# Batch attention with 128-query score tiles, joined half maxima and four batches summed on TensorE

## The chip, the cores and the metric

The kernel runs on one core of a Trainium2 chip. A core has five engines that work from their own queues in program order and meet at semaphores: TensorE (matmuls; its weight loads have a row of their own, PEld, in the profile), VectorE (DVE), ScalarE (ACT), GpSimd (POOL) and SyncE (SP, here the queue of the transfers). The metric is the device time of one launch in microseconds, lower is better.

## The reference, cut to what matters

The program is a stack of layers on 16 batches of 512 tokens with 128 features: a mixture of experts, an attention with 16 heads of 8 features, the mixture again, a dense layer, an attention along the sequence, a dense layer. The change touches the first attention alone. Its softmax runs over the batch (axis 1 of `scores`, whose axes are head, batch, query, key):

```python
Q = (x @ Wq.T + bq).reshape(B, S, H, dk)      # K and V alike; B, S, H, dk = 16, 512, 16, 8
scores = jnp.einsum('bqhd,bkhd->hbqk', Q, K)
attn = jax.nn.softmax(scores, axis=1)         # over the batch
heads = jnp.einsum('hbqk,bkhd->bqhd', attn, V).reshape(B, S, dm)
return heads @ Wo.T + bo
```

## The kernel before

The stage is `batch_attention` (L938 to L1217). It walks through 64 steps (`STEPS`): 16 heads times 4 pieces of 128 queries. Each step has 4 pairs, one for each piece `c` of 128 keys (`PIECES`), so there are 256 pairs. A pair handles all 16 batches: its scores are a tile of 128 keys (partitions) by 16 batches by 128 queries. Since that tile is twice what one buffer holds, a pair is cut into two units of 64 queries (`HALF`, `UNITS = 8` for a step). Three PSUM buffers `score0..2` of two banks each take the units in turn.

For a unit, TensorE makes 16 matmuls of 64 columns (L1065). VectorE takes the maximum over the 16 batches into `top` (L1129). TensorE subtracts it from the scores in PSUM with two matmuls against minus the identity (`shift`, L1075). ScalarE takes the exponential into `e` (L1178). For a pair, VectorE then sums `e` over the 16 batches into `total` (`add_up`, L1136), ScalarE makes the inverse as exp(-ln(total)) (`invert`, L1167 and L1170), GpSimd multiplies all of `e` by it in place (L1205), and TensorE multiplies by the values (`values_of`, 16 f32 matmuls, L1088) into the bank `heads`, which collects the four pairs of a step. ScalarE copies it out once for each step (`copy_heads`, L1160).

`e` has four buffers (`BUFS`), and the values of a pair come three pairs late (`LAG`). The order on each engine is written out in its `step` function and kept as written: on TensorE, for each pair, the two shifts, the two units of scores of the next pair, then the values of pair p-3; on VectorE the two maxima, then the sum of pair p-1; on ScalarE the two exponentials, the inverse of pair p-1, and after a step's last pair the copy of the heads of the step before. The values of a step's first pair (in the fourth pair, `c == LAG`) wait for that copy (`copied`, L1085). GpSimd also copies the values' slices for a new head (L1202), four small copies for each 16 pairs.

Lines of the mixture stage that are named further down: L471 and L473 are VectorE operations of 128x128 f32 with two inputs in SBUF, and L635 is a two-input operation of GpSimd.

## Time and profile before

| | us |
|---|---|
| median of 3 runs (3232.32 to 3238.24) | 3234.35 |
| the profiled execution's own time | 3239.15 |
| its span, first to last instruction | 3237.4 |
| busy in the span: TensorE, VectorE | 2651.7, 2665.5 |
| busy in the span: GpSimd, ScalarE | 2118.4, 1809.7 |
| first and last maximum of the stage start at | 844.0, 1988.1 |

The profile gives each instruction's engine, line, output and inputs, start and duration. The durations of neighbours on an engine can overlap a little, so a rate is best read from start to start. The granted clock is TensorE's, as a share of its higher level of 2.4 GHz. The times in the window queries count from the span's start.

### The profile page before, as it was taken

Reading aid. Unit: us, or ns where it says so; the run is one execution under the profiler, and the core shown is the slowest. Engines: PE = TensorE matmul, PEld = TensorE weight load, DVE = VectorE, ACT = ScalarE, POOL = GpSimd, SP = SyncE. Lnnn points to the kernel's source line nnn. Section 1 sums busy time; section 2 is a strip of 40 time slices with the busy share of each in tenths; the row PEclk is TensorE's granted clock in tenths of the full one; section 3 lists DMA queues with packets and bytes.
Section 4 is the critical chain, followed back from the end, with each engine's and each line's share of the span. In section 5 each row is a group of like instructions: output and inputs, shape, how many; then the busy total and the mean of one; then the engine's idle time right before and its main releaser. Section 6 shows DMA issues by size and latency. Waiting matters only on the chain. (4 is left out here: it accounts for less than half of the span.)

```text
span 3237.4 us, 77949 instructions
## 1 busy us (share of the span) xinstructions
PE 2651.7 (82%) x25776; PEld 2025.0 (63%) x25776; DVE 2665.5 (82%) x4396; ACT 1809.7 (56%) x3079; POOL 2118.4 (65%) x1318
## 2 busy tenths in 40 slices
PE   4989888977577777777777775698988898989989
PEld 3767666765455555555555554476766676768867
DVE  5777777768899999999999996577787786757766
ACT  4555555546466656566565654355555554656655
POOL 2555555546699999999999997455555554742246
PEclk9999999998799999999999998899999999989999
DMA  3000000015311111111111111000000000000001
GB/s 109 1 1 1 1 1 1 0 53 116 71 31 35 37 34 31 33 29 33 29 36 38 33 31 72 40 1 1 1 1 1 1 1 1 0 1 0 0 14 39
DMA packets 85625, 77.44 MB, mean 24 GB/s; under 512 B 62832, under 2 KB 71408, under 8 KB 83952
## 3 DMA queue, kind: packets, MB, share of 16 engines
q1 hardware_dynamic: 83360, 71.35, 8.1%
q10 hardware_dynamic: 2128, 4.62, 0.4%
q8 instruction: 42, 0.69, 0.1%
q14 instruction: 95, 0.78, 0.1%
HBM read 50.76 MB, written 25.17 MB: 23 GB/s over the span
## 5 line engine op out<-in xcount | busy, mean ns | idle before, releaser
L1205 POOL TENSOR_TENSOR heads_e<-heads_e,heads_inverse 128x2048 f32<-128x2048 f32 x256 | 1048.4, 4102 | 96.6 <-ACT heads_inverse L1170 91.5
L1178 ACT ACTIVATE heads_e<-heads_score 128x1024 f32<-128x1024 f32 x512 | 511.2, 1024 | 385.6 <-PE heads_score L1075 372.1
L1129 DVE TENSOR_REDUCE heads_top<-heads_score 128x64 fp32r<-128x1024 f32 x512 | 600.3, 1214 | 12.0 <-PE heads_score L1065 12.0
L1136 DVE TENSOR_REDUCE heads_total<-heads_e 128x128 f32<-128x2048 f32 x256 | 582.5, 2276 | 0.0
L635 POOL TENSOR_TENSOR moeb_h_low<-moeb_h,moeb_h_high 128x512 fp32r<-128x512 f32 x256 | 332.8, 1300 | 271.4 <-ACT moeb_h_high L581 271.1
L635 POOL TENSOR_TENSOR moea_h_low<-moea_h,moea_h_high 128x512 fp32r<-128x512 f32 x256 | 332.7, 1300 | 271.1 <-ACT moea_h_high L581 271.0
L1075 PE MATMUL heads_score<-heads_top,heads_minus 128*128 128x512 f32 x1024 | 364.3, 450 | 132.8 <-DVE heads_top L1129 126.7
L1088 PE MATMUL heads_heads<-heads_e,heads_values 128*32 128x128 f32 x8192 | 290.8, 281 | 115.5 <-ACT heads_heads_out L1160 112.4
L1075 PEld LDWEIGHTS heads_score<-heads_top,heads_minus 128*128 128x128 f32 x1024 | 160.6, 191 | 284.4 <-DVE heads_top L1129 265.1
L1065 PEld LDWEIGHTS heads_score<-heads_queries,heads_keys 128*128 128x128 bf16 x8192 | 266.4, 100 | 113.2 <-issue 74.6
L1065 PE MATMUL heads_score<-heads_queries,heads_keys 128*128 128x64 bf16 x8192 | 304.6, 196 | 32.9 <-DMA heads_queries<-thirds_q 18.7
L1088 PEld LDWEIGHTS heads_heads<-heads_e,heads_values 128*32 128x32 f32 x8192 | 220.7, 109 | 132.7 <-issue 83.7
L698 DVE TENSOR_TENSOR moeb_product<-moeb_gated,moeb_share 128x512 f32<-128x512 f32 x256 | 175.2, 684 | 125.8 <-ACT moeb_gated L608 112.3
L698 DVE TENSOR_TENSOR moea_product<-moea_gated,moea_share 128x512 f32<-128x512 f32 x256 | 175.2, 684 | 124.8 <-ACT moea_gated L608 113.4
L581 ACT ACTIVATE moeb_h_high<-moeb_h 128x512 fp32r<-128x512 f32 x256 | 160.6, 627 | 166.8 <-DVE moeb_h L703 165.9
L581 ACT ACTIVATE moea_h_high<-moea_h 128x512 fp32r<-128x512 f32 x256 | 160.6, 627 | 166.2 <-DVE moea_h L703 165.3
L608 ACT ACTIVATE moea_gated<-moea_gate 128x512 f32<-128x512 f32 x256 | 151.3, 591 | 137.9 <-PE moea_gate L256 137.7
L608 ACT ACTIVATE moeb_gated<-moeb_gate 128x512 f32<-128x512 f32 x256 | 151.3, 591 | 137.8 <-PE moeb_gate L256 137.6
L703 DVE TENSOR_TENSOR moeb_h<-moeb_product,moeb_up 128x512 f32<-128x512 f32 x256 | 175.9, 687 | 9.9
L703 DVE TENSOR_TENSOR moea_h<-moea_product,moea_up 128x512 f32<-128x512 f32 x256 | 175.9, 687 | 9.9
L254 PE MATMUL moeb_up<-moeb_high,wu_low 128*128 128x512 f32 x256 | 107.6, 420 | 45.1 <-DVE moeb_h L703 44.4
L254 PE MATMUL moea_up<-moea_high,wu_low 128*128 128x512 f32 x256 | 107.6, 420 | 44.8 <-DVE moea_h L703 44.1
(316 smaller groups left out, 6092.7 us busy)
## 6 DMA issues: line engine op xcount, KB each, us to landing
heads_keys<-thirds_k SPq DMA_DIRECT2D x512, 32.0 KB
heads_queries<-thirds_q SPq DMA_DIRECT2D x512, 32.0 KB
thirds_q<-heads_in_thirdsq SPq DMA_DIRECT2D x48, 128.0 KB, 2.3
thirds_k<-heads_in_thirdsk SPq DMA_DIRECT2D x48, 128.0 KB, 2.3
xT<-in_xT SPq DMA_DIRECT2D x16, 256.0 KB, 2.7
x_kept<-xT SPq DMA_DIRECT2D x1, 4096.0 KB, 11.1
heads_kept<-heads_heads_out SPq DMA_DIRECT2D x256, 16.0 KB
heads_out_heads<-heads_kept SPq DMA_DIRECT2D x4, 1024.0 KB, 14.0
```

Source lines behind the costliest of these rows:

```text
L581: nc.scalar.activation(h_high[u % hold][:, :], h[slot][:, :], ACT.Copy).then_inc(high_done, 1)
L608: nc.scalar.activation(gated[slot][:, :], gate[slot][:, :], ACT.Silu).then_inc(silu_done, 1)
L635: nc.gpsimd.tensor_tensor(h_low[u % hold][:, :], h[slot][:, :], h_high[u % hold][:, :], ALU.subtract).then_inc(low_done, 1)
L698: nc.vector.tensor_tensor(product[:, :], gated[slot][:, :], share[parity][:, :], ALU.mult).then_inc(product_done, 1)
L703: nc.vector.tensor_tensor(h[slot][:, :], product[:, :], up[slot][:, :], ALU.mult).then_inc(h_done, 1)
L1065: part = nc.tensor.matmul(score[slot][:, b * HALF:(b + 1) * HALF], keys[:, c, b * P:(b + 1) * P], queries[:, r, b * P + half * HALF:b * P ...
L1075: part = nc.tensor.matmul(score[slot][:, bank * 512:(bank + 1) * 512], minus[:, :], top[half][:, :].unsqueeze(1).broadcast_to([P, 8, HALF] ...
L1088: part = nc.tensor.matmul(heads_bank[32 * g:32 * g + 32, j * P:(j + 1) * P], values[:, c, b, :], e[c][:, b // 2, :, b % 2], start=(c == 0 ...
L1129: nc.vector.tensor_reduce(top[half][:, :], score[slot][:, :].rearrange("p (b q) -> p q b", b=BATCH), AX.X, ALU.max).then_inc(top_done, 1)
L1136: nc.vector.tensor_reduce(total[slot % 2][:, :], e[slot][:, :, :, :].rearrange("p a q t -> p q a t"), AX.XY, ALU.add).then_inc(summed, 1)
L1178: nc.scalar.activation(e[c][:, :, half * HALF:(half + 1) * HALF, :], score[slot][:, :].rearrange("p (a t q) -> p a q t", a=BATCH // 2, t=2 ...
L1205: nc.gpsimd.tensor_tensor(e[piece][:, :, :, :], e[piece][:, :, :, :], inverse[piece % 2][:, :].unsqueeze(1).unsqueeze(3).broadcast_to([P, ...
```

## The change

A pair's scores are no longer cut by queries but by batches: a half (`SIDE`) is 8 batches by all 128 queries, made by 8 matmuls of 128 columns. The PSUM tile is one `score` tensor with three slots; half 1 always takes slot 1, half 0 takes slots 0 and 2 in turn. VectorE takes the maximum of each half into `side_top` and joins the two with a `tensor_tensor` maximum into `top`, behind a wait on its own semaphore `side_done`. TensorE then shifts both halves, half 1 first, and ScalarE takes the exponentials in that order. VectorE sums only the first 12 batches (`2 * OWN`); TensorE adds the last four and VectorE's partial sum with five f32 matmuls against the identity into a new PSUM bank `part_sum` (its `add_up`, behind the values in each step). ScalarE's logarithm reads that bank; its inverse comes one pair later than before, between the two exponentials of a pair.

```diff
--- before.py
+++ after.py
@@ -943,16 +943,22 @@
 
     BUFS = 4
     LAG = 3
+    SIDE = BATCH // 2
+    COUPLES = BATCH // 2
+    OWN = 6
     with ExitStack() as ctx:
         m = Memory(nc, ctx, prefix)
-        score = [m.ps(f"score{i}", (P, BATCH * HALF)) for i in range(3)]
+        score = m.ps("score", (P, 3 * SIDE * P))
         heads_bank = m.ps("heads")
+        part_sum = m.ps("part_sum")
 
 
         keys = m.sb("keys", [P, PIECES, BATCH * P], BF16)
         queries = m.sb("queries", [P, 3, BATCH * P], BF16)
         e = [m.sb(f"e{i}", [P, BATCH // 2, P, 2], F32) for i in range(BUFS)]
-        top = [m.sb(f"top{i}", [P, HALF], F32R) for i in range(2)]
+        top = [m.sb(f"top{i}", [P, P], F32R) for i in range(2)]
+        side_top = [m.sb(f"side_top{i}", [P, P], F32) for i in range(2)]
+        side_done = m.sem("side_done")
         total = [m.sb(f"total{i}", [P, P], F32) for i in range(2)]
         log = m.sb("log", [P, P], F32)
         inverse = [m.sb(f"inverse{i}", [P, P], F32) for i in range(2)]
...
@@ -1054,29 +1060,47 @@
         def ends(s):
             return isinstance(s, int) and s == STEPS - 1
 
+        def side(c, half):
+
+            slot = 1 if half else c % 2 * 2
+            return score[:, slot * SIDE * P:(slot + 1) * SIDE * P]
+
+
         @block.tensor
         def _(pe):
             def scores(n, r, u):
 
-                c, half, slot = u // 2, u % 2, (2 * r + u) % 3
+                c, half = u // 2, u % 2
                 wait(pe, e_done, n - 2)
-                for b in range(BATCH):
-
+                for i in range(SIDE):
+                    b = half * SIDE + i
                     part = nc.tensor.matmul(
-                        score[slot][:, b * HALF:(b + 1) * HALF], keys[:, c, b * P:(b + 1) * P],
-                        queries[:, r, b * P + half * HALF:b * P + (half + 1) * HALF],
-                        start=(b % 8 == 0), stop=False, skip_group_check=True)
+                        side(c, half)[:, i * P:(i + 1) * P], keys[:, c, b * P:(b + 1) * P],
+                        queries[:, r, b * P:(b + 1) * P],
+                        start=(i % 4 == 0), stop=False, skip_group_check=True)
                 part.then_inc(scored, 1)
 
-            def shift(n, slot, half):
-
-                pe.wait_ge(top_done, n + 1)
+            def shift(pair, c, half):
+
+                if half:
+                    pe.wait_ge(top_done, pair + 1)
                 for bank in range(2):
                     part = nc.tensor.matmul(
-                        score[slot][:, bank * 512:(bank + 1) * 512], minus[:, :],
-                        top[half][:, :].unsqueeze(1).broadcast_to([P, 8, HALF]),
+                        side(c, half)[:, bank * 512:(bank + 1) * 512], minus[:, :],
+                        top[c % 2][:, :].unsqueeze(1).broadcast_to([P, 4, P]),
                         start=False, stop=True, skip_group_check=True)
                 part.then_inc(shifted, 1)
+
+            def add_up(pair, slot):
+                pe.wait_ge(e_done, (pair + 1) * 2)
+                wait(pe, log_done, pair)
+                out = part_sum[:, 0:P]
+                for b in range(2 * OWN, BATCH):
+                    nc.tensor.matmul(out, k.ident[:, :], e[slot][:, b // 2, :, b % 2],
+                                     start=(b == 2 * OWN), stop=False, skip_group_check=True)
+                pe.wait_ge(summed, pair + 1)
+                nc.tensor.matmul(out, k.ident[:, :], total[slot % 2][:, :], start=False,
+                                 stop=True, skip_group_check=True).then_inc(completed, 1)
 
             def values_of(pair, c, step, head):
                 pe.wait_ge(normed, pair + 1)
@@ -1099,8 +1123,8 @@
 
             def step(s, r):
                 for c in range(PIECES):
-                    for u in (2 * c, 2 * c + 1):
-                        shift(s * UNITS + u, (2 * r + u) % 3, u % 2)
+                    for half in (1, 0):
+                        shift(s * PIECES + c, c, half)
                     for u in (2 * c + 2, 2 * c + 3):
                         if u < UNITS:
                             score_unit(s, r, u)
@@ -1111,6 +1135,8 @@
                     elif not begins(s):
                         values_of(s * PIECES + c - LAG, c + PIECES - LAG, s - 1,
                                   (s - 1) // PIECES)
+                    if c or not begins(s):
+                        add_up(s * PIECES + c - 1, (c - 1) % PIECES)
 
             pe.wait_ge(minus_set, 1)
             pe.wait_ge(keys_padded, 1)
@@ -1118,30 +1144,35 @@
             for u in range(2):
                 score_unit(0, 0, u)
             over_steps(pe, step)
+            add_up(STEPS * PIECES - 1, PIECES - 1)
             for c in range(PIECES - LAG, PIECES):
                 values_of((STEPS - 1) * PIECES + c, c, STEPS - 1, HEADS - 1)
 
         @block.vector
         def _(dve):
-            def largest(n, slot, half):
-                dve.wait_ge(scored, n + 1)
-                wait(dve, shifted, n - 1)
-                nc.vector.tensor_reduce(
-                    top[half][:, :], score[slot][:, :].rearrange("p (b q) -> p q b", b=BATCH),
-                    AX.X, ALU.max).then_inc(top_done, 1)
+            def largest(pair, c):
+                for half in range(2):
+                    dve.wait_ge(scored, pair * 2 + half + 1)
+                    wait(dve, top_done, pair)
+                    nc.vector.tensor_reduce(
+                        side_top[half][:, :], side(c, half).rearrange("p (b q) -> p q b", b=SIDE),
+                        AX.X, ALU.max).then_inc(side_done, 1)
+                dve.wait_ge(side_done, (pair + 1) * 2)
+                wait(dve, shifted, (pair - 1) * 2)
+                nc.vector.tensor_tensor(top[c % 2][:, :], side_top[0][:, :], side_top[1][:, :],
+                                        ALU.max).then_inc(top_done, 1)
 
             def add_up(pair, slot):
                 dve.wait_ge(e_done, (pair + 1) * 2)
-                wait(dve, log_done, pair - 1)
+                wait(dve, completed, pair - 1)
                 nc.vector.tensor_reduce(total[slot % 2][:, :],
-                                        e[slot][:, :, :, :].rearrange("p a q t -> p q a t"),
+                                        e[slot][:, 0:OWN, :, :].rearrange("p a q t -> p q a t"),
                                         AX.XY, ALU.add).then_inc(summed, 1)
 
             def step(s, r):
                 for c in range(PIECES):
                     pair = s * PIECES + c
-                    for u in (2 * c, 2 * c + 1):
-                        largest(s * UNITS + u, (2 * r + u) % 3, u % 2)
+                    largest(pair, c)
                     if c or not begins(s):
                         add_up(pair - 1, (c - 1) % PIECES)
 
@@ -1162,9 +1193,10 @@
 
             def invert(pair, slot):
 
-                act.wait_ge(summed, pair + 1)
+                act.wait_ge(completed, pair + 1)
                 wait(act, inverse_done, pair)
-                nc.scalar.activation(log[:, :], total[slot % 2][:, :], ACT.Ln).then_inc(log_done, 1)
+                nc.scalar.activation(log[:, :], part_sum[:, 0:P],
+                                     ACT.Ln).then_inc(log_done, 1)
                 act.wait_ge(log_done, pair + 1)
                 wait(act, normed, pair - 1)
                 nc.scalar.activation(inverse[slot % 2][:, :], log[:, :], ACT.Exp,
@@ -1172,20 +1204,21 @@
 
             def step(s, r):
                 for u in range(UNITS):
-                    c, half, slot = u // 2, u % 2, (2 * r + u) % 3
+                    c, half = u // 2, 1 - u % 2
                     act.wait_ge(shifted, s * UNITS + u + 1)
                     wait(act, weighted, s * PIECES + c - BUFS + 1)
                     nc.scalar.activation(
-                        e[c][:, :, half * HALF:(half + 1) * HALF, :],
-                        score[slot][:, :].rearrange("p (a t q) -> p a q t", a=BATCH // 2, t=2),
+                        e[c][:, half * COUPLES // 2:(half + 1) * COUPLES // 2, :, :],
+                        side(c, half).rearrange("p (a t q) -> p a q t", a=COUPLES // 2, t=2),
                         ACT.Exp).then_inc(e_done, 1)
-                    if half and (c or not begins(s)):
-                        invert(s * PIECES + c - 1, (c - 1) % PIECES)
+                    if half and (c >= 2 or not begins(s)):
+                        invert(s * PIECES + c - 2, (c - 2) % PIECES)
                     if u == UNITS - 1 and not begins(s):
                         copy_heads(s - 1, (r - 1) % 3)
 
             nc.scalar.preload_act_table_set("natural_log_exp_and_others")
             over_steps(act, step)
+            invert(STEPS * PIECES - 2, PIECES - 2)
             invert(STEPS * PIECES - 1, PIECES - 1)
             copy_heads(STEPS - 1, 0)
 
```

## Rows read from the trace of the kernel before

**Rows 1.** Stretches: length; busy of PE, PEld, DVE, ACT, POOL; clock; DMA share, GB/s.

```profile
880.00:1000.00 120.00, 93.47 (x1829) 67.65 (x1830) 119.46 (x81) 72.51 (x115) 110.67 (x33) 0.99 0.14 37
...
1800.00:1980.00 180.00, 139.51 (x2750) 100.69 (x2742) 179.35 (x122) 108.76 (x172) 166.02 (x50) 0.99 0.11 29
```

**Rows 2.** Groups by line, 843 to 2004: busy and mean ns, idle before them.

```profile
L1205 POOL TENSOR_TENSOR heads_e<-heads_e,heads_inverse 128x2048 f32<-128x2048 f32 x256 | 1048.4, 4102 | 96.6 <-ACT heads_inverse L1170 91.5
L1129 DVE TENSOR_REDUCE heads_top<-heads_score 128x64 fp32r<-128x1024 f32 x512 | 600.3, 1214 | 12.0 <-PE heads_score L1065 12.0
L1136 DVE TENSOR_REDUCE heads_total<-heads_e 128x128 f32<-128x2048 f32 x256 | 582.5, 2276 | 0.0
L1178 ACT ACTIVATE heads_e<-heads_score 128x1024 f32<-128x1024 f32 x512 | 511.2, 1024 | 385.6 <-PE heads_score L1075 372.1
```

**Rows 3.** Instructions that touch `heads_top`: durations, first and last start.

```profile
L1129 DVE TENSOR_REDUCE heads_top<-heads_score x512: 1204/1214/1226, 844.0 to 1988.1; 128x64 fp32r<-128x1024 f32 x171
```

**Rows 4.** Timeline, one pair, 1409 to 1414: start, duration, instruction.

```profile
1409.26 2.34 DVE L1129 TENSOR_REDUCE heads_top<-heads_score 128x64 fp32r<-128x1024 f32 x2
...
1410.53 0.74 PE L1075 MATMUL heads_score<-heads_top,heads_minus 128*128 128x512 f32 x2 [0.57 <-DVE heads_top L1129]
1411.30 2.15 ACT L1178 ACTIVATE heads_e<-heads_score 128x1024 f32<-128x1024 f32 x2 [1.28 <-PE heads_score L1075]
1411.52 2.27 DVE L1136 TENSOR_REDUCE heads_total<-heads_e 128x128 f32<-128x2048 f32 x1
...
1411.66 0.73 PE L1075 MATMUL heads_score<-heads_top,heads_minus 128*128 128x512 f32 x2 [0.39 <-DVE heads_top L1129]
...
1412.23 1.11 PE L1065 MATMUL heads_score<-heads_queries,heads_keys 128*128 128x64 bf16 x32
...
1413.71 2.34 DVE L1129 TENSOR_REDUCE heads_top<-heads_score 128x64 fp32r<-128x1024 f32 x2
```

**Rows 5.** Line L473: duration ns, shortest, median, longest.

```profile
L473 DVE TENSOR_TENSOR moea_rest<-moea_rest,moea_thirds x16: 293/1322/1326, 41.6 to 670.4; 128x128 f32<-128x128 f32 x16
```

**Rows 6.** Timeline of the mixture, 80 to 82: VectorE beside GpSimd.

```profile
80.11 0.29 DVE L471 TENSOR_TENSOR moea_rest<-moea_weight,moea_thirds 128x128 f32<-128x128 f32 x1
...
80.58 1.29 POOL L635 TENSOR_TENSOR moea_h_low<-moea_h,moea_h_high 128x512 fp32r<-128x512 f32 x1 [2.37 <-ACT moea_h_high L581]
80.69 1.33 DVE L473 TENSOR_TENSOR moea_rest<-moea_rest,moea_thirds 128x128 f32<-128x128 f32 x1
```

**Rows 7.** Timeline, 1400 to 1407: the copy of the heads, two exponentials.

```profile
1400.47 0.31 ACT L1167 ACTIVATE heads_log<-heads_total 128x128 f32<-128x128 f32 x1 [0.38 <-DVE heads_total L1136]
1400.81 0.31 ACT L1170 ACTIVATE heads_inverse<-heads_log 128x128 f32<-128x128 f32 x1
1401.02 0.58 ACT L1160 ACTIVATE heads_heads_out<-heads_heads 128x512 f32<-128x512 f32 x1
1401.19 4.11 POOL L1205 TENSOR_TENSOR heads_e<-heads_e,heads_inverse 128x2048 f32<-128x2048 f32 x1 [0.36 <-ACT heads_inverse L1170]
...
1401.74 1.11 PE L1088 MATMUL heads_heads<-heads_e,heads_values 128*32 128x128 f32 x32 [1.77 <-ACT heads_heads_out L1160]
...
1402.79 1.20 PE L1075 MATMUL heads_score<-heads_top,heads_minus 128*128 128x512 f32 x4
1403.64 1.94 ACT L1178 ACTIVATE heads_e<-heads_score 128x1024 f32<-128x1024 f32 x2 [2.04 <-PE heads_score L1075]
```

**Rows 8.** Timeline of TensorE in the sequence attention, 2901 to 2903.

```profile
2901.99 1.06 PE L1513 MATMUL seq_y<-seq_turned,seq_v 128*128 128x128 f32 x8
2902.88 0.39 PE L1486 MATMUL seq_project<-wv_full,seq_full 128*128 128x128 f32 x2
```

**Rows 9.** The stretches' view again, for the projection stage ahead.

```profile
780.00:843.00 63.00, 30.86 (x157) 23.70 (x156) 48.57 (x123) 29.78 (x50) 38.13 (x32) 0.78 0.57 123
```

**Rows 10.** Timeline at the stage's start, lower clock.

```profile
845.29 2.35 PE L1075 MATMUL heads_score<-heads_top,heads_minus 128*128 128x512 f32 x4 [0.46 <-DVE heads_top L1129]
...
846.55 2.16 ACT L1178 ACTIVATE heads_e<-heads_score 128x1024 f32<-128x1024 f32 x2 [10.07 <-PE heads_score L1075]
```

More of the change, by code:

```diff
@@ L963, in batch_attention @@
         (keys_padded, queries_padded, zeroed, minus_set, queries_loaded, stored, scored, top_done,
-         shifted, e_done, summed, log_done, inverse_done, normed, v_copied, weighted,
+         shifted, e_done, summed, completed, log_done, inverse_done, normed, v_copied, weighted,
          copied) = m.sems("keys_padded queries_padded zeroed minus_set queries_loaded stored "
-                          "scored top_done shifted e_done summed log_done inverse_done normed "
-                          "v_copied weighted copied")
+                          "scored top_done shifted e_done summed completed log_done inverse_done "
+                          "normed v_copied weighted copied")
         keys_loaded = [m.sem(f"keys_loaded{i}") for i in range(PIECES)]
```

## The prediction

> **What bounds the kernel now.** The busy line of the page puts VectorE and TensorE level over the whole span, which decides nothing, because the program has several stages. So I went to the busy time by stretches, which cuts out the batch attention. In each of four stretches from 880 to 1980 us (the first and the last stand there) VectorE is busy for over 99% of the time (119.46 of 120), TensorE for 78%, GpSimd for 92%, ScalarE for 60% [rows 1]. VectorE sets the pace of this stage. The groups by line say with what: two maxima and one sum for each pair (a pair is one head's 128 queries against one piece of 128 keys, for all 16 batches; there are 256) [rows 2]. On the timeline two maxima begin at 1409.26, the sum at 1411.52, the next maxima at 1413.71, so a pair takes 4.45 us; start to start, a maximum costs 1.13 us (2.26 for two) and the sum 2.19 us, since the durations overlap by some 0.08 us [rows 4]. Over the stage the 512 maxima start between 844.0 and 1988.1 us, which makes 4.478 us for each pair with the hiccups in it [rows 3].
>
> The reader should also see who comes next. GpSimd's multiplication by the inverse takes 4.10 us for each pair [rows 2]. And no VectorE instruction of this stage has two inputs in SBUF: the maxima read PSUM, the sum reads `e` alone. That matters below.
>
> **The change part by part.** *VectorE.* Each pair still has two maxima over 1024 elements, 1.13 us each by the row, though they now fold 8 values into each of 128 results instead of 16 into each of 64. The sum shrinks from 16 batches to 12: between 1024 and 2048 elements the rows rise from 1.13 to 2.19 us, so 1536 elements cost 1.66. New is the join, a two-input operation of 128x128 f32 with both inputs in SBUF. The nearest row, L471 of the mixture stage, is one of the same size and takes 0.29 us [rows 6]. The join waits for the second maximum's end (1.21 instead of 1.13, and some 0.05 for the semaphore). VectorE alone would need 1.66 + 1.13 + 1.21 + 0.05 + 0.27 = 4.32 us for a pair, 0.13 less than now.
>
> *The join beside GpSimd.* This term decides. L473 in the mixture is the same operation on the same shape as L471; its shortest is 293 ns, but its median is 1322 [rows 5]. The timeline shows why. L473 begins at 80.69, while GpSimd's two-input L635 runs from 80.58 to 81.87; L473 ends at 82.02, which is 0.15 us after GpSimd's end. L471, which ran with GpSimd idle, took 0.29 [rows 6]. So a VectorE instruction with two SBUF inputs that starts beside a two-input GpSimd instruction stands until that one has ended.
>
> The Trainium skill ("SBUF — State Buffer", section "Who interferes with whom") says that a VectorE instruction with two SBUF inputs contends with a GpSimd instruction that reads SBUF, and that whichever issued first keeps the shared ports for its whole instruction while the other blocks. By that rule the join would stand for the rest of a 4.10 us multiplication; by the length of wait that the rows show it would stand for about 1.03 us, which is a rival below. The rows agree with the rule for instructions of 1.3 us, and no row shows a longer one.
>
> *Where the join falls.* I count from the end of a join, J. The shift's matmuls start 0.06 later (1411.66 against the maximum's end at 1411.60), and the exponential of half 1 follows 0.77 after them (1410.53 to 1411.30) [rows 4]. The logarithm of pair p-2 now stands directly behind that exponential in ScalarE's queue, 0.92 after its start (two exponentials take 1.94 with 1.02 each) [rows 2, 7]. The inverse follows 0.34 after the logarithm, and GpSimd's multiplication starts 0.38 after the inverse (1400.47, 1400.81, 1401.19) [rows 7]. So the multiplication of p-2 starts at J + 2.47 and ends at J + 6.57. Nothing else holds it: TensorE completed the sum of p-2 in the step before, and GpSimd is free, since the join of p itself waited for its last multiplication. Meanwhile VectorE does its short sum (to J + 1.9) and two maxima (to J + 4.20; their scores are there by J + 1.8 and J + 2.6) and wants the next join at J + 4.25. That is 1.8 us after the multiplication has started, in every pair. The join then ends 0.15 after the multiplication, and the loop closes: 0.06 + 0.77 + 0.92 + 0.34 + 0.38 + 4.10 + 0.15 = 6.72 us for a pair.
>
> *Bounds of the hold.* No row shows one against an instruction of 4.10 us. From below: no hold at all, where TensorE's loop takes over (below), or one only as long as seen, 1322 - 293 = 1.03 us [rows 5]. From above: the whole rest of the multiplication. I take the whole, since the wait in the row ends with GpSimd's instruction and not before it.
>
> *TensorE.* The scores go from 32 matmuls of 64 columns to 16 of 128. The 32 take 1.11 us [rows 4], some 29 ns each start to start, so at most 58 for 128 columns. The addition costs five f32 matmuls of 128 columns. L1513 has eight records (two for each f32 matmul of that shape) between 2901.99 and the next line's start at 2902.88, so 0.111 each, and ten are 1.11 us [rows 8]. The step of a pair is then: shift to exponential 0.77, exponential 1.02, 0.05, eight scores 0.56, values 1.05 (1401.74 to 1402.79), addition 1.11, in sum 4.56 us [rows 2, 4, 7]. In every fourth step the values wait for ScalarE's copy of the heads, now behind one more exponential: 0.77 + 0.92 + 0.34 + 0.21 + 0.92 + 0.58 + 0.14 = 3.88 after the shift instead of 2.40, so that step takes 6.04 [rows 7]. Both lie under 6.72, so the held join hides them. Without the hold they cost 0.11 and 1.59 us against today's 4.45, and that is the second rival.
>
> *The clock.* TensorE will pause some 2 us before each shift. The stage before was granted 0.99 [rows 1]; the second half of the projection stage ahead of it, where TensorE also stops and starts, got 0.78 [rows 9]. At the lower level of 1.2 GHz the shift to the exponential took 1.26 (845.29 to 846.55) instead of 0.77 [rows 10]. I take 0.9 for the stage, an estimate between the two rows: a fifth of the time at the lower level, 0.10 us for each pair, so 6.82. The ends are 6.72 and 7.21.
>
> *Ends of the stage.* The hold starts with the fourth join, since the first inverse comes in the third pair: 2 steps of 4.45 and 253 of 6.82 make 1734 us, against 255 x 4.478 = 1142 before: +592. At the tail the two last multiplications (4.10 each) start behind the last step's values and addition, some 3 us later than now, an estimate from the terms above.
>
> Sum: +595 us. The profiled execution has a span of 3237.4 and a time of 3239.15, 4.8 above the median of 3234.35. On the median the forecast is 3830.
>
> **The rivals.** *Hold only as long as seen* (1.03 us): the join ends at J + 4.25 + 1.03 + 0.29 = 5.57; three such steps and one of 6.04 have a mean of 5.69; 2 x 4.45 + 253 x 5.69 - 1142 + 3 is +309, so 3544. For it: no row is longer. Against: the wait ended with GpSimd's instruction. Chance 0.04.
>
> *No hold; TensorE's in-order queue becomes the bound.* Three steps of 4.56 and one of 6.04, mean 4.93; 255 x 4.93 - 1142 + 3 is +118, so 3353. For it: the sum above, and TensorE already waits 1.77 us for that copy today [rows 7], which VectorE's pace hides. Against: L473. Chance 0.07.
>
> *VectorE keeps the pace with less work*: 4.32 instead of 4.45 us, 255 x 0.13 = 33 us less, so 3201. This is the side on which the change is faster. It needs a join that meets a free port, so a multiplication that has ended by J + 4.25, when it only starts at J + 2.47; and a TensorE step under 4.32, where I count 4.56. Chance 0.04, and 0.01 for a gain that such a step cancels to no change.
>
> *Hold and the lower clock throughout*: 7.21 us, 253 x 0.39 = 99 more, 3929. It lies within the forecast's case.
>
> **How the numbers follow.** Hold for the whole multiplication: 0.84, at 3830. Its range goes from 6.50 us for a pair (all my gaps together 0.2 too long, 3749) to 7.3 (lower clock, some steps bound by TensorE, 3950); rounded outward it is 3740 to 3960, and I give that 0.79 of the 0.84. The other cases, 0.16 together, are left outside. Faster by over 0.2% (about what a measurement of this kernel can tell from no change) 0.04, within 0.2% 0.01, slower 0.95.
>
> **What would show it.** In the stage the join's group has a mean near 2.5 us (6.72 - 4.25) instead of 0.29, and each join ends 0.15 us after a multiplication. Multiplications start some 2.5 us after a join's end, with GpSimd idle for about 2.6 us between them; VectorE looks busy while it stands; a pair takes 6.7 to 6.9 us. If the join's group reads 0.3 us, the forecast falls, and the engine without a pause tells the second rival (TensorE) from the third (VectorE). A join near 1.3 us tells the first. A granted clock near 0.5 in the stage would move the time to the upper end.

## The result, and the profile after

The changed kernel takes 3831.82 us (3830.99 to 3832.14) beside 3234.91 for the kernel before: a ratio of 1.1844, 95% interval 1.1824 to 1.1865, or 596.9 us more. It lies in the batch attention. Its joins start from 845.1 to 2578.8 us, which is 6.80 us for each of 255 pairs, where the maxima of the kernel before made 4.478 [rows 3].

The busy time by stretches of the kernel after, with the columns of [rows 1]:

```profile
880.00:1000.00 120.00, 85.88 (x1114) 66.70 (x1107) 116.25 (x72) 44.49 (x76) 73.92 (x22) 0.98 0.08 21
...
1400.00:2000.00 600.00, 449.29 (x5454) 351.85 (x5455) 553.26 (x353) 223.28 (x374) 365.40 (x113) 0.92 0.08 21
...
2400.00:2560.00 160.00, 119.00 (x1464) 93.25 (x1457) 147.92 (x95) 59.06 (x99) 98.40 (x29) 0.93 0.06 17
```

VectorE still looks busy, for 92% of the long stretch (553.26 of 600), TensorE for 75%. GpSimd fell from 92% to 61%. From these shares alone one would say that VectorE is the bound and has got more work. The groups by line of the stage show what that busy time is (busy, mean ns of one, idle before):

```profile
L1238 POOL TENSOR_TENSOR heads_e<-heads_e,heads_inverse 128x2048 f32<-128x2048 f32 x256 | 1045.3, 4083 | 693.6 <-ACT heads_inverse L1202 693.6
L1157 DVE TENSOR_REDUCE heads_side_top<-heads_score 128x128 f32<-128x1024 f32 x512 | 602.9, 1219 | 118.4 <-PE heads_score L1077 102.7
L1162 DVE TENSOR_TENSOR heads_top<-heads_side_top 128x128 fp32r<-128x128 f32 x256 | 584.0, 2281 | 14.6
...
L1168 DVE TENSOR_REDUCE heads_total<-heads_e 128x128 f32<-128x1536 f32 x256 | 445.2, 1739 | 2.0 <-ACT heads_e L1210 2.0
L1088 PE MATMUL heads_score<-heads_top,heads_minus 128*128 128x512 f32 x1024 | 367.2, 489 | 332.9 <-DVE heads_top L1162 332.9
```

The maxima cost what they did (1219 ns, 1214 in [rows 2]), and the sum fell from 2276 to 1739 ns. The new line is the join: 584.0 us in 256 instructions. The durations of its line (shortest, median, longest) say that most of them stand:

```profile
L1162 DVE TENSOR_TENSOR heads_top<-heads_side_top x256: 291/2519/2849, 845.1 to 2578.8; 128x128 fp32r<-128x128 f32 x128
```

It is one operation on one shape, 291 ns at the shortest and 2519 in the median. At 0.29 us each, 256 joins would be 74 us; the other 510 are standing. GpSimd in turn waits 693.6 us for the inverse, which hangs on the join, and TensorE's shift 332.9 us for the join itself. The timeline shows the loop once around (start, duration, instruction, idle before it and who ended it):

```profile
1710.39 4.09 POOL L1238 TENSOR_TENSOR heads_e<-heads_e,heads_inverse 128x2048 f32<-128x2048 f32 x1 [2.58 <-ACT heads_inverse L1202]
...
1712.19 2.43 DVE L1162 TENSOR_TENSOR heads_top<-heads_side_top 128x128 fp32r<-128x128 f32 x1
...
1714.55 1.74 DVE L1168 TENSOR_REDUCE heads_total<-heads_e 128x128 f32<-128x1536 f32 x1
...
1714.67 1.21 PE L1088 MATMUL heads_score<-heads_top,heads_minus 128*128 128x512 f32 x4 [0.38 <-DVE heads_top L1162]
1715.54 1.02 ACT L1210 ACTIVATE heads_e<-heads_score 128x1024 f32<-128x1024 f32 x1 [3.83 <-PE heads_score L1088]
...
1716.39 2.35 DVE L1157 TENSOR_REDUCE heads_side_top<-heads_score 128x128 f32<-128x1024 f32 x2
1716.46 0.27 ACT L1198 ACTIVATE heads_log<-heads_part_sum 128x128 f32<-128x128 f32 x1
...
1716.76 0.31 ACT L1202 ACTIVATE heads_inverse<-heads_log 128x128 f32<-128x128 f32 x1
...
1717.15 4.08 POOL L1238 TENSOR_TENSOR heads_e<-heads_e,heads_inverse 128x2048 f32<-128x2048 f32 x1 [2.67 <-ACT heads_inverse L1202]
...
1718.78 2.60 DVE L1162 TENSOR_TENSOR heads_top<-heads_side_top 128x128 fp32r<-128x128 f32 x1
```

GpSimd's multiplication ends at 1714.48, the join at 1714.62. The next multiplication starts 2.53 later and ends at 1721.23; the next join wants to run at 1718.78 and ends at 1721.38, which is 0.15 after it, as L473 did in [rows 6].

### The profile page after: what moved, and what is told of

Read it like the earlier page. It is cut to its first block and busy times, and to the rows that moved or that the text cites. A ratio compares the mean times of both kernels' runs of the same rounds, so it can differ in the third digit from the quotient of the medians.

```text
span 3829.2 us, 75824 instructions
## 1 busy us (share of the span) xinstructions
PE 3054.0 (80%) x24240; PEld 2395.9 (63%) x24240; DVE 3136.6 (82%) x4652; ACT 1767.0 (46%) x3079; POOL 2121.9 (55%) x1318
## 5 line engine op out<-in xcount | busy, mean ns | idle before, releaser
L1238 POOL TENSOR_TENSOR heads_e<-heads_e,heads_inverse 128x2048 f32<-128x2048 f32 x256 | 1045.3, 4083 | 693.6 <-ACT heads_inverse L1202 693.6
L1210 ACT ACTIVATE heads_e<-heads_score 128x1024 f32<-128x1024 f32 x512 | 520.1, 1016 | 1094.0 <-PE heads_score L1088 1094.0
L1157 DVE TENSOR_REDUCE heads_side_top<-heads_score 128x128 f32<-128x1024 f32 x512 | 602.9, 1219 | 118.4 <-PE heads_score L1077 102.7
L1088 PE MATMUL heads_score<-heads_top,heads_minus 128*128 128x512 f32 x1024 | 367.2, 489 | 332.9 <-DVE heads_top L1162 332.9
L1162 DVE TENSOR_TENSOR heads_top<-heads_side_top 128x128 fp32r<-128x128 f32 x256 | 584.0, 2281 | 14.6
L635 POOL TENSOR_TENSOR moea_h_low<-moea_h,moea_h_high 128x512 fp32r<-128x512 f32 x256 | 333.2, 1302 | 269.3 <-ACT moea_h_high L581 269.2
L635 POOL TENSOR_TENSOR moeb_h_low<-moeb_h,moeb_h_high 128x512 fp32r<-128x512 f32 x256 | 333.1, 1301 | 264.5 <-ACT moeb_h_high L581 264.5
L1088 PEld LDWEIGHTS heads_score<-heads_top,heads_minus 128*128 128x128 f32 x1024 | 205.2, 222 | 411.9 <-DVE heads_top L1162 381.8
L1168 DVE TENSOR_REDUCE heads_total<-heads_e 128x128 f32<-128x1536 f32 x256 | 445.2, 1739 | 2.0 <-ACT heads_e L1210 2.0
L1077 PE MATMUL heads_score<-heads_queries,heads_keys 128*128 128x128 bf16 x4096 | 363.4, 246 | 60.1 <-ACT heads_e L1210 41.4
L1077 PEld LDWEIGHTS heads_score<-heads_queries,heads_keys 128*128 128x128 bf16 x4096 | 286.1, 113 | 178.9 <-issue 105.1
L1099 PE MATMUL heads_part_sum<-heads_e,ident 128*128 128x128 f32 x2048 | 302.6, 289 | 0.5 <-ACT heads_log L1198 0.5
L1099 PEld LDWEIGHTS heads_part_sum<-heads_e,ident 128*128 128x128 f32 x2048 | 252.4, 189 | 54.3 <-issue 38.4
L703 DVE TENSOR_TENSOR moeb_h<-moeb_product,moeb_up 128x512 f32<-128x512 f32 x256 | 175.8, 687 | 9.9
```

The lines of the kernel that those rows point to most:

```text
L635: nc.gpsimd.tensor_tensor(h_low[u % hold][:, :], h[slot][:, :], h_high[u % hold][:, :], ALU.subtract).then_inc(low_done, 1)
L1077: part = nc.tensor.matmul(side(c, half)[:, i * P:(i + 1) * P], keys[:, c, b * P:(b + 1) * P], queries[:, r, b * P:(b + 1) * P], start=(i % ...
L1088: part = nc.tensor.matmul(side(c, half)[:, bank * 512:(bank + 1) * 512], minus[:, :], top[c % 2][:, :].unsqueeze(1).broadcast_to([P, 4, P] ...
L1099: nc.tensor.matmul(out, k.ident[:, :], e[slot][:, b // 2, :, b % 2], start=(b == 2 * OWN), stop=False, skip_group_check=True)
L1157: nc.vector.tensor_reduce(side_top[half][:, :], side(c, half).rearrange("p (b q) -> p q b", b=SIDE), AX.X, ALU.max).then_inc(side_done, 1)
L1162: nc.vector.tensor_tensor(top[c % 2][:, :], side_top[0][:, :], side_top[1][:, :], ALU.max).then_inc(top_done, 1)
```

## The experiments

Two theories stood after the result. Either the join stands because both of its inputs are in SBUF while GpSimd reads SBUF (then one input cures it, and shorter GpSimd instructions shorten it), or the dependence around the loop (join, shift, exponential, inverse, multiplication) is too long as such. E1 to E4 tell these apart, E5 takes away what comes next, E6 to E12 ask what the other part of the change, the sum on TensorE, is worth by itself.

**E1: the join with one input.** The two halves lie in one tile, and a reduction over its two halves joins them. Order, waits and sizes stay.

```diff
-        side_top = [m.sb(f"side_top{i}", [P, P], F32) for i in range(2)]
+        side_top = m.sb("side_top", [P, 2, P], F32)
...
-                nc.vector.tensor_tensor(top[c % 2][:, :], side_top[0][:, :], side_top[1][:, :],
-                                        ALU.max).then_inc(top_done, 1)
+                nc.vector.tensor_reduce(top[c % 2][:, :],
+                                        side_top[:, :, :].rearrange("p h q -> p q h"),
+                                        AX.X, ALU.max).then_inc(top_done, 1)
```

> The changed kernel, but the two half maxima lie in one SBUF tile and are joined by a reduction with one input (2 x 128 elements) instead of a two-input maximum; the result is the same. Theory (a VectorE instruction with two SBUF inputs stands until GpSimd's multiplication ends): the join falls from 2.28 us to about 0.35, nothing holds it, and the step is set by TensorE's queue as in the second rival: 4.56 us, and 6.04 in every fourth step where the values wait for the copy of the heads, mean 4.93, so about 3353 us. Rival A (the join is late because its inputs are late, not because of the port): no change, about 3832. Rival B (without the hold VectorE sets the pace): 4.4 us for a pair, about 3215.

Measured: 3354.76 us, ratio to the kernel before 1.0354 (1.0324 to 1.0384). So 477 of the 597 us go with one input. On its timeline and in the durations of its line the reduction no longer stands:

```profile
1508.10 4.10 POOL L1239 TENSOR_TENSOR heads_e<-heads_e,heads_inverse 128x2048 f32<-128x2048 f32 x1 [0.24 <-ACT heads_inverse L1203]
...
1509.80 0.43 DVE L1162 TENSOR_REDUCE heads_top<-heads_side_top 128x128 fp32r<-128x256 f32 x1
```

```profile
L1162 DVE TENSOR_REDUCE heads_top<-heads_side_top x256: 423/429/442, 844.8 to 2110.8; 128x128 fp32r<-128x256 f32 x128
```

All 256 take 423 to 442 ns, though the multiplication runs around the one shown from end to end. The dependence around the loop is what it was, so the hold was the cause. The Trainium skill ("SBUF — State Buffer", section "Who interferes with whom") says that a VectorE instruction with at most one SBUF input does not contend with GpSimd as long as it is outside the 2-port performance modes (in which it uses the ports that it shares with GpSimd as well), and that a `tensor_reduce` never contends on this chip; the 442 ns at most agree.

E1 changes the kind of operation together with the number of its SBUF inputs. A line of the mixture in the trace of the kernel before tells these two apart. L703 is a `tensor_tensor` with one input in SBUF and the other (`up`) in PSUM:

```profile
L703 DVE TENSOR_TENSOR moea_h<-moea_product,moea_up x256: 686/687/691, 46.8 to 707.4; 128x512 f32<-128x512 f32 x128
```

Of the 512 such instructions in the two mixtures, 354 run wholly inside a run of GpSimd's L635, and they take 686 to 691 ns like the others. So a `tensor_tensor` is not held as such; L473 and the join, which are, have both inputs in SBUF. One input is not enough for every operation, though: L1422 of the sequence attention, a `tensor_scalar` of 128x512, takes 486 to 491 ns by itself and 1019 to 1182 in the 14 cases that begin while GpSimd's L1392 runs, and each of the 14 ends 0.28 us after it.

What is left over the kernel before is TensorE, whose shifts wait only 5.9 us for the joins in E1; in the change they waited 332.9. The joins make 4.965 us for a pair ((2110.8 - 844.8) / 255), against 4.93 in the prediction's second rival. Three steps of four take 4.58 to 4.75, the fourth 5.92, where the values wait for the copy of the heads, as the waits of TensorE in the stage say (total, times, longest):

```profile
PE heads_heads L1112 <- ACT heads_heads_out L1192: 85.3, 62, 1.4
```

**E2: the multiplication in two halves**, of some 2.1 us each, with the two-input join of the change.

```diff
-                        nc.gpsimd.tensor_tensor(
-                            e[piece][:, :, :, :], e[piece][:, :, :, :],
+                        for part in range(2):
+                            some = e[piece][:, part * 4:(part + 1) * 4, :, :]
+                            scaled = nc.gpsimd.tensor_tensor(
+                                some, some,
...
+                        scaled.then_inc(normed, 1)
```

> The changed kernel, but GpSimd's multiplication of a pair is two instructions of 8 batches each, about 2.05 us, one directly behind the other; the same result. Theory (the hold lasts for one GpSimd instruction): the first half runs from J + 2.47 to J + 4.52, the join is ready at J + 4.2 and stands some 0.4 us. If VectorE is served between the halves, the join ends at J + 4.7, takes 0.5 to 0.8 us, and TensorE's queue sets the step: about 3350 to 3400 us. If GpSimd's second half gets the ports first, the join stands as long as before and the time stays at about 3832. Rival A (the join costs 2.3 us by itself): 2.28 us for the join and 3832, and this can be told from the second outcome by whether joins still end 0.15 us after a multiplication.

Measured: 3384.23 us (one run). The join's mean is 590 ns, 911 at the longest:

```profile
1503.18 4.30 POOL L1240 TENSOR_TENSOR heads_e<-heads_e,heads_inverse 128x1024 f32<-128x1024 f32 x2 [0.43 <-ACT heads_inverse L1202]
...
1504.88 0.60 DVE L1162 TENSOR_TENSOR heads_top<-heads_side_top 128x128 fp32r<-128x128 f32 x1
```

The join got through between two GpSimd instructions that stood one behind the other: it ends at 1505.48, while the pair of them runs on to 1507.48. All 253 joins behind the third end 0.145 to 0.157 us after the first of the two halves. So what holds it is one instruction, not a busy GpSimd, and the rest of that instruction is the price.

**E3: VectorE sums all 16 batches again**, TensorE only carries the sum into PSUM.

```diff
-    OWN = 6
+    OWN = 8
...
-                nc.tensor.matmul(out, k.ident[:, :], total[slot % 2][:, :], start=False,
+                nc.tensor.matmul(out, k.ident[:, :], total[slot % 2][:, :], start=True,
```

> The changed kernel, but VectorE sums all 16 batches and TensorE only carries that sum into its bank with one matmul; the same result. VectorE gets 0.53 us more work for a pair, TensorE 0.89 less. Theory (the pair's loop is shift, exponential, logarithm, inverse, multiplication, join; VectorE's sum lies under the stand of the join): the time stays within 15 us of 3832, and the join's mean falls by about the 0.53 us, to some 1.75. Rival B (VectorE, which looks busy for 93% of the stage, is the bound): 256 x 0.53 = 136 us more, about 3968, with the join still near 2.3. Rival C (TensorE's addition matters): 256 x 0.89 = 228 us less, about 3604.

Measured: 3830.74 us (one run), 1.1 from the change. VectorE has about 0.5 us more to do for each pair, and the time stays: the join starts later and stands for less. Its mean is 2.03 us instead of 2.28, so the expected 1.75 was missed: a part of the 0.53 us went into time that VectorE had spent on waiting for scores in the change (its median join starts only 0.34 later, 4.49 instead of 4.16 after the end of the last one). The granted clock was lower than in the change (0.86 in the stretch from 1400 to 2000 us, 0.92 there), but pairs at the higher level took as long, 6.66 us in the median against 6.67. Inside this loop VectorE's sum costs nothing, and neither does TensorE's addition.

**E4: only the order on ScalarE is changed**: the inverse stands ahead of the pair's first exponential, not behind it.

```diff
+                    if half and (c >= 2 or not begins(s)):
+                        invert(s * PIECES + c - 2, (c - 2) % PIECES)
                     nc.scalar.activation(
                         e[c][:, half * COUPLES // 2:(half + 1) * COUPLES // 2, :, :],
...
-                    if half and (c >= 2 or not begins(s)):
-                        invert(s * PIECES + c - 2, (c - 2) % PIECES)
```

> The changed kernel with one change of order: ScalarE does the inverse of pair p-2 before the first exponential of pair p instead of behind it. No work is added or removed. Theory (the join collides because the multiplication starts at J + 2.5): the multiplication can start as soon as TensorE has completed the sum, near the end of the step before, about 1.5 to 2 us earlier; the join stands for some tenths only. Loop: addition complete 4.84 after the shift, 0.05 + 0.34 + 0.38 to the multiplication, 4.10, 0.15, 0.06, less one step: 9.92 - T = T, so about 4.96 us for a pair, 6.05 in every fourth, mean some 5.2 to 5.3: 3420 to 3450 us, join 0.3 to 1.2 us. Rival A (the join costs 2.3 us by itself): 2.28 us and at least 3800.

Measured: 3421.14 us (one run). The join's median is 525 ns, its longest 1425:

```profile
1503.31 4.09 POOL L1238 TENSOR_TENSOR heads_e<-heads_e,heads_inverse 128x2048 f32<-128x2048 f32 x1 [1.14 <-ACT heads_inverse L1202]
...
1506.46 1.09 DVE L1162 TENSOR_TENSOR heads_top<-heads_side_top 128x128 fp32r<-128x128 f32 x1
```

The multiplication now starts without waiting for the shift and the exponential, so it ends at 1507.40, soon after the join asks; the join ends 0.15 after it again. The rule of the hold is untouched, only its place moved. Of the 597 us, 411 go by two lines moved on another engine.

**E5: E1, and the copy of the heads one exponential earlier.**

```diff
+                    if u == UNITS - 2 and not begins(s):
+                        copy_heads(s - 1, (r - 1) % 3)
...
-                    if u == UNITS - 1 and not begins(s):
-                        copy_heads(s - 1, (r - 1) % 3)
```

> The join as a one-input reduction (as in the run before), and ScalarE's copy of the heads moved from behind the last exponential of a step to ahead of that step's last pair; the same result. In the reduction's run the pairs took 4.58 to 4.75 us and every fourth 5.92. Theory (TensorE's in-order queue is the bound there, and the fourth step's excess is its wait for the copy, 0.92 + 0.92 + 0.34 + 0.21 us behind other ScalarE work): every fourth step falls to about 4.65, 64 x (5.92 - 4.65) = 81 us less, about 3274. Rival (the long fourth step has another cause, the queries' transfer or the loop's branch): no change, about 3355.

Measured: 3275.63 us, ratio 1.0120 (1.0100 to 1.0141). The long fourth step is gone, and the joins make 4.64 us. The stretch from 1200 to 1600 us:

```profile
1200.00:1600.00 400.00, 380.97 (x5345) 308.22 (x5344) 383.77 (x347) 220.24 (x366) 359.17 (x107) 1.00 0.13 34
```

TensorE is busy for 95% at a clock of 1.00, VectorE for 96%. Which of them sets the pace is read from the waits: in this stretch TensorE's shifts do not wait for the joins at all (0.0 us), while the maxima still wait 4.9 us for scores. So with the hold and the copy out of the way it is TensorE's own order, with the addition in it, that sets the pace, 0.16 us for a pair above the kernel before, and VectorE is close behind.

**E6 to E8: the sum on TensorE without the wide scores.** These are the kernel before with VectorE summing fewer batches and TensorE adding the rest by the identity, the copy of the heads early, and the inverse two pairs back as in the change; no join. E6: 14 batches on VectorE, the addition behind the values.

```diff
+    OWN = 7
...
+                for b in range(2 * OWN, BATCH):
+                    nc.tensor.matmul(out, k.ident[:, :], e[slot][:, b // 2, :, b % 2],
+                                     start=(b == 2 * OWN), stop=False, skip_group_check=True)
```

> One part of the change alone, on the kernel before: its 64-query units and maxima without a join, but VectorE sums 14 batches and TensorE adds two and the partial sum (three f32 matmuls) behind the values; the inverse comes one pair later, between the exponentials, and the copy of the heads comes early. The same result. Theory (the loss of the change lies in the join and in TensorE's longer queue, not in a smaller sum): VectorE needs 2 x 1.13 + 1.93 = 4.19 us; TensorE 1.13 to the second shift, 0.47, 0.93 scores, 1.12 values, 0.67 addition, 4.32 to 4.4; so 4.2 to 4.45 us for a pair, 10 to 60 us under the kernel before, about 3200. Rival (TensorE's addition costs more than its matmuls, since shifts wait behind it): 4.6 us and more, 3270 or slower.

Measured: 3253.29 us, ratio 1.0054 (1.0035 to 1.0074), a miss by 53. The usual pair does take 4.22 us, but one in twelve takes 7.0 to 8.5. Twelve pairs are one turn of TensorE's loop.

E7: the same, with the addition between the two shifts and one pair later, so that TensorE has it while it waits for the second maximum.

```diff
                         shift(s * UNITS + u, (2 * r + u) % 3, u % 2)
+                        if u % 2 == 0 and (c >= 2 or not begins(s)):
+                            add_up(s * PIECES + c - 2, (c - 2) % PIECES)
```

> As the run with the sum alone (14 batches on VectorE, three f32 matmuls on TensorE, on the kernel before), but TensorE adds between the two shifts of a pair, where it waits for the second maximum, and the addition comes one pair later. Theory: the addition fills TensorE's wait of about 0.6 us between the shifts, so TensorE's step is some 3.7 us and VectorE (4.19) or GpSimd (4.10 and its small copies) sets the pace: 4.2 to 4.3 us for a pair, 45 to 70 us under the kernel before, about 3180. Rival (the second shift is now late and the loop from maximum to maximum grows): no gain, 3235 or more.

Measured: 3228.09 us, ratio 0.9970 (0.9958 to 0.9983). The usual pair takes 4.19 us, as worked out, and every twelfth 6.1 to 8.4; what the 19 long ones take over 4.19 sums to 59 us. TensorE's waits name no engine for them:

```profile
PE heads_score L1077 <- issue: 56.0, 19, 3.2
```

The trace says beside it that the packets of TensorE's instruction queue rose from 42 in the kernel before (41 in the change) to 214:

```profile
q8 instruction: 214, 3.51, 0.4%
```

E8: E6 with 12 batches on VectorE, so all five matmuls of the change.

```diff
-    OWN = 7
+    OWN = 6
```

> As the run with the sum alone behind the values, but with the change's own share: VectorE sums 12 batches, TensorE adds four and the partial sum with five f32 matmuls. Theory (TensorE's queue becomes the bound): 4.32 + 0.45 = 4.75 to 4.85 us for a pair, 70 to 95 us over the kernel before, about 3320. Rival (VectorE still sets the pace, now 3.92, or GpSimd with 4.10): 4.2 us, about 3170.

Measured: 3323.40 us (one run): TensorE's queue is the bound, 4.68 us for a usual pair, and 19 stalls again (36.8 us together). E5 has the same share of the sum and the same early copy, but the wide scores and the one-input join, and takes 4.64 us. So at this share of the sum the wide scores as such cost nothing; the change loses by its two-input join, and then by two more batches on TensorE (E6 takes 4.22 where E8 takes 4.68).

**E9: is it the length of the loop's body?** The kernel before, its arithmetic and order untouched, with six steps in a turn of TensorE's loop in place of three.

```diff
-            over_steps(pe, step)
+            for r in range(3):
+                step(r, r)
+            with pe.Fori(0, (STEPS - 4) // 6) as i:
+                for r in range(6):
+                    step(i * 6 + (3 + r), r % 3)
+            step(STEPS - 1, 0)
```

> The kernel before, with TensorE's loop written out for six steps in a turn in place of three: the same instructions are executed in the same order, only the body of the loop is about twice as long. If the stalls of 3 us in every twelfth pair come from a loop body that no longer stays loaded, the packets of TensorE's instruction queue rise from 42 to about 200 and more, each of the about 10 turns has a stall of about 3 us, and the time is up to 30 us above the kernel before, about 3260, less where TensorE's idle time beside VectorE hides a part. If the stalls came from the additions or their waits themselves, the packets stay near 42 and the time near 3236.

Measured: 3272.21 us, ratio 1.0107 (1.0089 to 1.0125), with 183 packets. Nine pairs, 24 apart, take 8.3 to 8.8 us, all others are as before, and what the nine are over 4.45 sums to 36.5 us, which is the whole difference (36). TensorE's timeline at two jumps back:

```profile
1010.23 2.07 PE L1075 MATMUL heads_score<-heads_top,heads_minus 128*128 128x512 f32 x4 [2.76 <-issue]
...
1122.83 2.07 PE L1075 MATMUL heads_score<-heads_top,heads_minus 128*128 128x512 f32 x4 [2.92 <-issue]
```

**E10: E7 with the addition for every second pair only**, to make the body shorter.

```diff
-                        if u % 2 == 0 and (c >= 2 or not begins(s)):
+                        if u % 2 == 0 and c % 2 == 0 and (c >= 2 or not begins(s)):
```

> The version in which TensorE adds four batches between the shifts, but for every second pair only; for the others VectorE sums all sixteen. If the loop body, which then has about 148 TensorE instructions for a pair, stays loaded: about 42 packets of the instruction queue, no stall of 3 us in every twelfth pair, and steps of 4.19 and 4.45 us in turn, mean 4.32: about 40 us below the kernel before, about 3196. If the body is still too long: about 200 packets, a stall in every twelfth pair, and about 3250.

Measured: 3265.83 us, ratio 1.0097 (1.0079 to 1.0115). (The edit adds two batches, not the four that the expectation names.) The pairs take 4.19 and 4.45 in turn, but the 19 stalls are there in full (64.0 us, up to 3.5, and 214 packets). The body is still too long: the trace has about 142 TensorE instructions for a pair of the kernel before, 148 here and 155 in E7, so between 1704 and 1782 for twelve pairs.

**E11: E7 written out in full**, 64 steps without a jump. **E12: E7 with six steps in a turn** (the loop of E9).

```diff
-            over_steps(pe, step)
+            for s in range(STEPS):
+                step(s, s % 3)
```

> The version in which TensorE adds two batches between the shifts of every pair, with TensorE's loop written out in full: 64 steps in a row, no turn. The kernel before with six steps in a turn had its stalls of 3 us at nine turns, one for each jump back, and none between. If it is the jump back to code that no longer stays loaded that stalls, and code that runs straight on is loaded in time, no stall is left: 256 pairs of 4.19 us, about 59 us less than with the loop (the sum of what its 19 long pairs are over 4.19), so about 3169, 67 below the kernel before. If code that runs straight on is loaded too late as well, the stall comes about every 100 instructions or the pace goes to that of the loading, and the time is at or above 3228.

> The same version with six steps in a turn of TensorE's loop. If each jump back costs one stall, whatever the length of the body, nine stalls of about 3.1 us are left in place of 19: about 31 us less than with three steps in a turn, so about 3197. If the stalls go with the length of the body (twice as much to load at each jump), nine stalls of twice the length, and about 3228 as before.

Measured: E11 3165.18 us, ratio 0.9783 (0.9766 to 0.9801): 71 us faster than the kernel before, the best version here. No pair takes over 4.69, and TensorE's waits for issue at the shift are gone from the list. Its maxima and the stretch from 1200 to 1600 us:

```profile
L1147 DVE TENSOR_REDUCE heads_top<-heads_score x512: 1202/1210/1225, 843.6 to 1913.1; 128x64 fp32r<-128x1024 f32 x171
```

```profile
1200.00:1600.00 400.00, 371.11 (x7067) 303.71 (x7060) 400.00 (x288) 244.16 (x406) 395.92 (x119) 1.00 0.14 37
```

VectorE is busy for 400.00 of 400 us. Much code is loaded here too (178 packets), but TensorE does not stand for it. So the sum on TensorE, at two batches and with the scores left as they were, gives 71 us together with its place between the shifts, the early copy, the later inverse and the written-out loop. About 66 of them are the 0.26 us by which a usual pair is shorter (4.45 to 4.19, 255 times). The kernel before was not run with its loop written out; since its pairs take 4.45 us and 4.478 in the mean, that alone could give it some 7 us at most, an estimate.

E12 took 3209.22 us, ratio 0.9920 (0.9899 to 0.9941), between its two expectations: nine stalls in place of 19, but longer ones, 4.1 us each (37.2 in nine) where E7 has 2.9. A stall comes with each jump back. Its length does not follow the body's alone: it is 3.4 us in E10 and 1.9 in E8, whose body is longer than those of E10 and E7. What sets it stays open.

## Why the prediction was right

- **Who sets the pace, and the hold.** The deciding term was a join held for the rest of a GpSimd instruction of 4.10 us, longer than any seen before. It was held so: all 253 joins behind the third end 0.14 to 0.16 us after a multiplication, and the hold went or shrank in E1, E2 and E4 as one input, a shorter GpSimd instruction and an earlier one let expect. The first rival, a hold of only 1.03 us, would have given joins of 1.32 us; their median is 2.52. The forecast's 2.5 was a mean, and the mean is 2.28: the maxima waited for their scores 75 times, 102.7 us in all, where the forecast had the scores ready in time. The join then began later (1.72 us in the median where the wait was over 0.5) and still ended with the multiplication, so this miss cost nothing.
- **The loop.** 6.82 us for a pair, measured 6.816 between the ends of the joins behind the third. From a join's end to the next multiplication it is 2.53 us in the pair shown, forecast 2.47, and GpSimd idles for 2.58 and 2.67 there, forecast 2.6. That the mean came out to the hundredth is luck: the 162 pairs at the higher clock take 6.68 in the mean, 0.04 less than the forecast's 6.72, and the slower pairs bring the mean up by 0.13 where 0.10 was put.
- **The clock.** Taken as 0.9, it was 0.92 to 0.93 over most of the stage, and 0.98 at its start. Pairs that TensorE ran at the lower level (1.25 us from the shift to the exponential) take 7.04 to 7.16 us, forecast 7.21.
- **What the hold hid.** E3 showed that VectorE's and TensorE's work under it cost nothing. Without it TensorE's step came out at 4.58 to 4.75 (forecast 4.56) and every fourth at 5.92 (6.04), in E1; the price of the second rival, 3353, met the 3355 of E1.
- **VectorE alone.** The sum lasts 1.74 us; less the overlap of 0.08 that the durations have, this is the 1.66 of the forecast. The maxima kept their 1.22. The join alone takes 0.29 (0.27), so the third rival's 4.32 was the right size for VectorE's own work. The hold, and behind it TensorE, left no room for it; and since the first maximum waits for its scores, a join starts 4.16 after the end of the last one in the median, not the 4.05 that the terms of this rival make (the working of the hold had 4.25).
- **Two terms missed in size.** The first two steps were put at 4.45 us and took 5.7, since the maxima there wait for scores at the start (3.04 us once). And the end of the stage costs more than the 3 us allowed: from the last maximum's end to the end of the last multiplication there were 11 us before and there are 17.5 from the last join's end now. Together these are some 6 us too little in the forecast; 253 pairs at 6.816 instead of 6.82 give back 1. The sum was still near, +595 against 597; that it is nearer than these terms is luck, as runs of the kernel before differ among themselves by as much (3232 to 3238).

## What to carry to other kernels

Before an elementwise operation with two SBUF inputs is put on VectorE, look for what GpSimd runs beside it: the price is the rest of that instruction, each time, and if the instruction's own start hangs on the result, the two become a loop. A reduction over one tile that holds both inputs does the same work for 0.43 us without a hold. And when an edit lengthens the body of an engine's loop, look at the packets of its instruction queue and for an idle stretch without a releaser once in each turn; writing the loop out can be worth more than the edit.

## What the runs showed that was not expected

TensorE stalled at each jump back of its loop when the body of a turn had about 1780 instructions in the trace (E10), and not at about 1700 (the kernel before); nothing between was run. The stall was 2.9 us in the mean in E7, where nine packets more are loaded for each jump ((214 - 42) / 19), and 4.1 us in E12. Code without a jump was loaded without a stall (E11). The Trainium skill ("Runtime: NRT & Kernel Launch", section "Instruction fetch mechanics") says that straight code is loaded ahead block by block, and that a jump to code which isn't loaded stops the engine until it is; E9 and E11 agree. It gives 2048 instructions as TensorE's store.
